# Expert results gathered by token, masks laid out input-first and multiplied in place, one early fill

**Profiler page.** One profiled execution on the slowest core, in us unless ns is written; L12 is line 12 of the kernel. 1 busy time (PEld: TensorE's weight loads), 2 busy tenths in 40 slices (PEclk: granted clock), 3 DMA queues, 4 the chain that ended last, 5 costly groups with the idle time before them and its releaser, 6 DMA issues. The chain is left out here.

```text
span 269.2 us, 3922 instructions
## 1 busy us (share of the span) xinstructions
PE 176.0 (65%) x1105; PEld 153.3 (57%) x1105; DVE 171.4 (64%) x466; ACT 95.0 (35%) x199; POOL 125.6 (47%) x151
## 2 busy tenths in 40 slices
PE   0389999579896820069989999957930598766000
PEld 0189986379685710048868887856720596655000
DVE  4844458737776880687898889857350299987300
ACT  1564556025556420064646735431400122311000
POOL 2410677107787773121310423641763057888760
PEclk9999999968999995557999999959555569999555
DMA  6999999474888311999993000310444999691110
GB/s 196 317 305 237 353 371 341 154 221 143 283 270 281 131 53 29 332 287 266 293 280 99 0 4 0 117 42 0 177 171 132 340 260 273 202 324 67 46 50 0
DMA packets 44394, 50.11 MB, mean 186 GB/s; under 512 B 3487, under 2 KB 41810, under 8 KB 44376
## 3 DMA queue, kind: packets, MB, share of 16 engines
q1 hardware_dynamic: 39256, 39.36, 50.7%
q0 software_dynamic: 5120, 10.54, 10.6%
HBM read 26.71 MB, written 27.36 MB: 201 GB/s over the span
## 5 line engine op out<-in xcount | busy, mean ns | idle before, releaser
L378 POOL DMA_INDIRECT rows_by_expert<-tok,row x32 | 31.8, 993 | 31.0 <-DMA rows_by_expert<-ones_f 13.7
L1038 PE MATMUL O<-w_exp,load_hi 128*128 (+1 forms) x128 | 38.1, 326 | 10.5 <-DVE load_lo L749 10.3
L543 ACT CAST load_hi<-XT 128x512 fp32r<-128x512 f32 x32 | 18.7, 587 | 67.8 <-PE XT L1024 67.8
L382 POOL DMA_INDIRECT out_x<-tok,ids x32 | 32.4, 1014 | 13.6 <-issue 7.2
L382 POOL DMA_INDIRECT results_by_token<-ys,ids x32 | 32.6, 1020 | 12.0 <-issue 7.1
L375 POOL TENSOR_TENSOR rstd<-var_eps,neg_half 128x4 f32<-128x4 f32 x12 | 12.6, 1047 | 54.3 <-DVE var_eps L641 54.2
L1038 PEld LDWEIGHTS O<-w_exp,load_hi 128*128 128x128 f32 x128 | 26.7, 208 | 14.7 <-issue 8.1
L1038 PE MATMUL O<-w_exp,load_lo 128*128 (+1 forms) x128 | 34.6, 299 | 0.0
L1024 PE MATMUL XT<-ident,xs 128*128 128x128 f32 x128 | 21.6, 300 | 19.1 <-DMA xs<-rows_by_expert 19.0
L749 DVE TENSOR_TENSOR load_lo<-XT,load_hi 128x512 fp32r<-128x512 f32 x32 | 21.9, 686 | 17.5 <-ACT load_hi L543 17.4
L1024 PEld LDWEIGHTS XT<-ident,xs 128*128 128x128 f32 x128 | 16.2, 154 | 20.9 <-DMA xs<-rows_by_expert 20.9
(11 more groups left out here) (142 smaller groups left out, 408.2 us busy)
## 6 DMA issues: line engine op xcount, KB each, us to landing
rows_by_expert<-ones_f SPq DMA_DIRECT2D x8, 1032.0 KB, 15.1
xs<-rows_by_expert SPq DMA_DIRECT2D x16, 516.0 KB, 4.4
mask_raw<-in_L_ffn_expert_masks SPq DMA_DIRECT2D x8, 512.0 KB, 5.0
rows_by_expert<-ones_f SPq DMA_DIRECT2D x4, 1024.0 KB, 15.4
tok<-rows_by_expert SPq DMA_DIRECT2D x4, 1024.0 KB, 7.6
tok<-in_L_attn_x SPq DMA_DIRECT2D x4, 512.0 KB, 5.7
mask_raw<-in_L_ffn_expert_masks SPq DMA_DIRECT2D x2, 1024.0 KB, 15.0
tok<-results_by_token SPq DMA_DIRECT2D x4, 512.0 KB, 5.6
```

The source lines that it names most:

```text
L378: pool.indirect_dma_start(xs_dram[L], bass.IndirectOffsetOnAxis(ap=row[:, t:t + 1], axis=0), tok[:, t, 0:ROW[L]], None, bounds_check=LAST_ ...
L382: pool.indirect_dma_start(result_rows[L], bass.IndirectOffsetOnAxis(ap=ids[:, b:b + 1], axis=0), src, None, bounds_check=TOKENS - 1, oob_i ...
L543: act.copy(xs_hi[:, b, :], XT[b][:, :]).then_inc(xt_out, 1)
L1038: ins = pe.matmul(O[b][:, s * D:(s + 1) * D], part[:, b, (s * KC + k) * P:(s * KC + k + 1) * P], w_exp[:, bass.ds(2 * q + s, 1), k, :].rea ...
```

**Timings so far.**

| what | before |
|---|---|
| median of 3 runs, us | 269.95 (268.38 to 271.85) |
| profiled execution, its span, us | 269.2 |
| PE / DVE / ACT / POOL busy, us | 176.0 / 171.4 / 95.0 / 125.6 |
| moved by DMA | 50.11 MB in 44394 packets |
| indirect transfers on POOL: scatter (L378) / results (L382) / output (L382) | 32 / 32 / 32 |
| their busy time, us | 31.8 / 32.6 / 32.4 |

**Reference program.**

```python
def ffn(x, weight, scale, expert_masks, router_w):      # 32 experts, top 1
    probs = softmax(x @ router_w.T)
    w_scaled = clip(round(weight / 0.5), -1, 1) * scale[:, None]
    out = zeros
    for e in range(32):
        y = x @ (w_scaled * expert_masks[e]).T
        out = where(argmax(probs) == e, y * max(probs), out)
    return out
def attn(x, Wv, Wg, bg, Wq, bq, Wo):
    store = (x @ Wv) * sigmoid(x @ Wg + bg) * s          # s = sqrt(1 - 0.95)
    mem = smear(store, 0.95)                             # scan along the sequence
    return (mem * sigmoid(x @ Wq + bq) * s) @ Wo
x = x + 0.5 * ffn(layernorm(x), ...)
x = x + attn(layernorm(x), ...)
x = x + 0.5 * ffn(layernorm(x), ...)
```

**Patch.**

- Results: each chunk of four experts is stored by one plain transfer into a table by expert; when all chunks are in, GpSimd gathers the results of each tile of tokens with the row numbers that the scatter used (16 indirect transfers), and VectorE adds them to x, after the second stage too. Rows then carry neither a token's number nor x nor its weight, so the second table, its fill and the loads of x by expert go.
- Masks: they are laid out on the host with inputs on the partitions, as are the base weight, the router and the attention weights. They land where the expert weights will stand and are multiplied in place, two experts in one operation. TensorE's transposes of masks, weight and router go, and the test for low bits takes a chunk of four experts at once.
- Transfers: the masks come from ScalarE's queue, two chunks ahead of everything, the others after the last group is normalised. The fill writes zeros, once, in four transfers with x's last two groups between them.
- The stages are unrolled.

The diff, cut to its core:

```diff
-    xs_dram = [nc.dram_tensor(f"rows_by_expert{L}", (E * P, ROW[L]), F32, kind="Internal").ap() for L in range(2)]
-    ys_dram = nc.dram_tensor("results_by_token", (TOKENS, D), F32, kind="Internal").ap()
+    xs_dram = nc.dram_tensor("rows_by_expert", (E * P, D), F32, kind="Internal").ap()
+    ys_dram = nc.dram_tensor("results_by_expert", (E * P, D), F32, kind="Internal").ap()
+    xs_fill = xs_dram.rearrange("(p c n) d -> p c (n d)", p=P, c=FILLS)          # FILLS = 4
 # sync
+            def load_rows(L, c):
+                if c >= 2:
+                    sp.wait_ge(xt_full, XT_EXP[L] + HALF * (c - 1))
+                b = c % 2
                 sp.dma_start(xs[:, b * CHUNK:(b + 1) * CHUNK, :],
+                             xs_tiles[:, c * CHUNK:(c + 1) * CHUNK, :]).then_inc(xs_in[b], 16)
+            def send_results(L, c):
+                b = c % 2
+                sp.wait_ge(y_out, PAIRS * L + HALF * (c + 1))
+                sp.dma_start(ys_tiles[:, c * CHUNK:(c + 1) * CHUNK, :],
+                             ys[:, b * CHUNK:(b + 1) * CHUNK, :]).then_inc(y_sent[b], 16)
+            def experts(L):
+                for c in range(CHUNKS):
+                    if c + 2 < CHUNKS:
+                        load_rows(L, c + 2)
+                    send_results(L, c)
+            load_x(0)
+            sp.dma_start(rT[:, :, :], router_T).then_inc(r_in, 16)
+            load_x(1)
+            sp.dma_start(w_nat[:, :, :], weight_T).then_inc(w_in, 16)
+            sp.dma_start(bias_in[:, :], bias).then_inc(b_in, 16)
+            sp.wait_ge(fill_done, 1)
+            for c in range(FILLS):
+                sp.dma_start(xs_fill[:, c], w_mask[:, E - CHUNK:E].rearrange("p e k d -> p (e k d)")).then_inc(filled, 16)
+                if c < 2:
+                    load_x(2 + c)
 ...
+            experts(1)
             rounds(1)
+            for u in range(TILES // 2):
+                sp.wait_ge(out_done, 2 * (u + 1))
+                sp.dma_start(out_rows[:, pair(u), :], xt[:, pair(u), :]).then_inc(stored, 16)
 # gpsimd
+            def take_tile(t, done):
+                pool.indirect_dma_start(yt[:, t, :], None, ys_dram,
+                                        bass.IndirectOffsetOnAxis(ap=row[:, t:t + 1], axis=0),
+                                        bounds_check=LAST_ROW, oob_is_err=False).then_inc(done, 16)
-            return_results(0)
+            all_sent(0)
             rounds(0)
+            take(0)
+            take(1)
             inv_std("A", 0, QA)
+            take(2)
             inv_std("A", 1, QA + 1)
+            take(3)
 ...
-            return_results(1)
+            all_sent(1)
+            rounds(1)
+            for g in range(GROUPS):
+                take(g)
 # scalar
+            def load_masks(c):
+                act.dma_start(w_mask[:, c * CHUNK:(c + 1) * CHUNK], masks_T[:, c * CHUNK:(c + 1) * CHUNK]
+                              ).then_inc(mask_in[c], 16)
+            for c in range(2):
+                load_masks(c)
             normalise_ffn(0, 0)
 ...
             normalise_ffn(0, 3)
+            for c in range(2, CHUNKS - 1):
+                load_masks(c)
             copy_T_ffn(0, 2)
             copy_T_ffn(0, 3)
+            act.wait_ge(filled, 16 * FILLS)
+            load_masks(CHUNKS - 1)
 # vector
-            def build_weight(e, b):
-                dve.wait_ge(mask_T, e + 1)
+            def build_weights(u):
+                dve.wait_ge(mask_tested, u // HALF + 1)
+                dve.tensor_tensor(w_exp[:, pair(u)].rearrange("p e k o -> p e (k o)"),
+                                  w_mask[:, pair(u)].rearrange("p e k o -> p e (k o)"),
+                                  w_qT[:, :, :].rearrange("p k o -> p (k o)").unsqueeze(1).to_broadcast([P, 2, KC * D]),
                                   ALU.mult).then_inc(w_ready, 1)
+            def add_ffn(L, g, done):
+                dve.wait_ge(half_done, 1 + GROUPS * L)
                 for j in range(J):
                     t = g * J + j
+                    if j % 2 == 0:
+                        dve.wait_ge(taken[t // 2], 2 * 16 * (L + 1))
+                    dve.scalar_tensor_tensor(out=xt[:, t, :], in0=yt[:, t, :], scalar=half_w[:, t:t + 1],
+                                             in1=xt[:, t, :], op0=ALU.mult, op1=ALU.add).then_inc(done, 1)
 ...
-            rounds(1)
             experts(1)
+            rounds(1)
+            for g in range(GROUPS):
+                add_ffn(1, g, out_done)
```

More of the change, by code:

```diff
@@ L42, with macaron_block @@
 AHEAD = 16
-def macaron_block(nc, x, wv, wg, bg, wq, bq, wo, weight, scale, masks, router, out):
+FLAG_TURN = 11
+def macaron_block(nc, x, att_w, bias, weight_T, scale, masks_T, router_T, out):
     B, S, D = x.shape
-    E = masks.shape[0]
+    E = masks_T.shape[1]
     TOKENS = B * S
@@ L90, in sems @@
             return [sem(name) for name in names]
+        with nc.sbuf_tensor("w_mask", [P, E, KC, D], F32) as w_mask:
+            pass
         w_exp = sb("w_exp", [P, E, KC, D], F32R)
[L94 to L102, removed]
+        ring = sb("ring", [P, TILES, D])
+        xs, ys, yt = ring[:, 0:BODY], ring[:, BODY:2 * BODY], ring
+        xf = sb("xf", [P, TILES, D])
+        xt = sb("xt", [P, TILES, D])
         xfT = sb("xfT", [P, KC, GT])
@@ L115, in macaron_block @@
         load = sb("load", [P, KC, GT])
-        low_bits = load[:, 0, 0:KC * D].bitcast(BF16).rearrange("p (b n) -> p b n", b=2)
+        low_bits = load[:, :, :].rearrange("p k t -> p (k t)").bitcast(BF16)
         load_hi = sb("load_hi", [P, KC, GT], F32R)
@@ L185, in macaron_block @@
         w_in, r_in, b_in, scale_in, att_in = sems("w_in", "r_in", "b_in", "scale_in", "att_in")
-        mask_in = sems("mask_in0", "mask_in1", "mask_in2", "mask_in3")
-        ids_set, cleared = sems("ids_set", "cleared")
+        mask_in = sems(*[f"mask_in{c}" for c in range(CHUNKS)])
+        fill_done, filled = sems("fill_done", "filled")
         iota_done, ident_done, ones_f_done, below_done = sems("iota_done", "ident_done", "ones_f_done", "below_done")
         ones_done, consts_done, neg_half_done = sems("ones_done", "consts_done", "neg_half_done")
[L190 to L193, removed]
+        bias_ready, low_done, quant_done = sems("bias_ready", "low_done", "quant_done")
+        wo_scaled, w_hi_done, w_lo_done = sems("wo_scaled", "w_hi_done", "w_lo_done")
+        mask_tested, w_ready = sems("mask_tested", "w_ready")
         ln = {k: {s: sem(f"ln{k}_{s}") for s in ("stats", "mv", "var", "rstd", "nmr", "xn")} for k in "FA"}
@@ L202, in macaron_block @@
         xs_in = sems("xs_in0", "xs_in1")
[L203 to L208, removed]
+        y_full, y_out = sems("y_full", "y_out")
+        y_sent = sems("y_sent0", "y_sent1")
+        turns, sp_turns = sems("turns", "sp_turns")
+        taken = sems(*[f"taken{u}" for u in range(TILES // 2)])
+        out_done, stored = sems("out_done", "stored")
         x1_done, x2_done = sems("x1_done", "x2_done")
@@ L212, in macaron_block @@
         ld_done, ld_hi_done, ld_lo_done, o_ready = sems("ld_done", "ld_hi_done", "ld_lo_done", "o_ready")
-        rd = [{s: sem(f"rounds{L}_{s}") for s in ("ids", "cur", "edge", "row", "scat", "row_free", "tile_free", "rows", "mask",
-                                                  "T", "xT", "w", "y", "yread", "yout", "back", "cleared")} for L in range(2)]
+        rd = [{s: sem(f"rounds{L}_{s}") for s in ("cur", "edge", "row", "scat", "row_free", "tile_free", "rows", "mask",
+                                                  "T", "xT", "w", "y", "yout", "back", "taken")} for L in range(2)]
         F, A = [("F", False)] * 2, [("A", True)] * 2
@@ L234, in macaron_block, with pair, sent, row_use @@
         LO_EXP = [lo_before(XT_EXP[L]) for L in range(2)]
-        Y_CREDIT, W_CREDIT, M_CREDIT = 2, 2, 2
         def tiles(g):
             return slice(g * J, (g + 1) * J)
[L240 to L249, removed]
+        def pair(u):
+            return slice(2 * u, 2 * u + 2)
+        def sent(L, n):
+            return 16 * (CHUNKS // 2 * L + n)
+        def row_use(L, q):
+            return 16 * (CHUNKS // 2 * L + q // BP + 1)
         def rounds_needed(eng, L):
@@ L259, in _ @@
         def _(sp):
[L260 to L267, removed]
@@ L278, in _ @@
[L278 to L292, removed]
@@ L319, in rounds @@
-                    sp.wait_ge(v["tile_free"], ROUNDS * E + 1)
[L320 to L326, removed]
-            sp.wait_ge(qT_full, 1)
-            sp.wait_ge(scattered, 16 * TILES)
-            load_rows(0, 0, 0)
-            load_rows(0, 1, 1)
-            next_masks(0, 1)
-            with sp.Fori(0, E // BODY - 1) as i:
-                for b in range(2):
-                    next_rows(0, 2 * i + b + 2, b)
-                    next_masks(i + 1, b)
@@ L356, in _ @@
-            for b in range(2):
-                sp.wait_ge(returned[b], 16 * E)
```

(200 more changed lines are left out.)

284 lines of the change are left out of this document (59 added, 225 removed).

**Outcome.** Slower: a run takes 3.0% more time than it did.

| | before | after |
|---|---|---|
| median, us | 269.35 (268.38 to 271.85, 4 runs) | 277.37 (275.43 to 278.37, 4 runs) |
| ratio | | 1.0304, 95% interval 1.024 to 1.0367 |
| span of the profiled execution, us | 269.2 | 275.7 |
| moved by DMA, MB / packets | 50.11 / 44394 | 43.64 / 26722 |

The account below looks back on a forecast made before the run. The prediction took GpSimd's indirect transfers to bound both expert stages. From 269.95 us, +13.5 (second stage), -4 (first stage) and -2 (start and shorter rows) gave 277.5; it took 276, range 264 to 285.

Parts of the forecast that it names:

- The main step: Second stage: gathers need every expert's result, so 16 of them stand behind the stage, 20.7 us.
- The second stage 13.5 us longer: Second stage, from rows in SBUF to the end: 72 us after the change against 58.4 before.
- first pair: Second stage, its beginning: about 5 us to the first pair of experts, an estimate.
- fifteen pairs: Second stage: 15 pairs of experts at 2.0 us each make 30 us.
- last results out: Second stage, behind the pairs: the last transfer out takes 4 us, like the row load.
- landing, add, store and end: Second stage, behind the last gather: landing 3.2 us, add 1, store 3, program's end 5.
- The first stage 4 us shorter, at 2.3 us a pair: First stage, to the next layer's first reciprocal deviation: about 55.5 us against 59.4, with VectorE still building weights.
- The gathers of the later groups: Behind the first stage: only four gathers count, 5.2 us; later ones hide behind the first group.
- the attention layer, taken as unchanged: Between the two expert stages: the attention stays as it was.
- About 1.5 us gained at the start, by an earlier fill: Start: scatters wait for the fill until 28.32 us; masks go ahead in longer pieces, about 1.5 us gained, uncertain.
- Rows half as long in the second scatter: 0.5 us gained: Second scatter: rows half as long give perhaps 0.5 us.
- The case in which the forecast would have turned to a faster kernel: Both stages' pairs at 1.6 us and the fill 4 us earlier: 259 us; chance of faster 0.14.

**Why the prediction was right.**

A slower kernel at 276 us was forecast, and 277.4 was measured. The main step held. That the time came out so close is luck: the errors of the other steps nearly cancelled.

- *The main step: gathers that need every expert's result can't be hidden in the stage, so 16 of them, some 20.7 us, stand behind the second stage.* This is the main cause of the measured outcome. In the changed kernel they run from 249.54 to 270.12 us, 20.6 us, and beside them run only the adds and stores of tiles already gathered. With the second stage's gathers moved inside it (they then read the first stage's results) the kernel took 258.1 us, 4.9% below the kernel before instead of 3.0% above, while the stage itself kept its 36 us. With plain loads in the gathers' place it took 266.0. Halving the indirect transfers didn't help: the stage with 32 inside it took 58.4 us to the end, the one with 16 behind it 67.3.
- *The second stage 13.5 us longer.* It is 8.9 longer (58.4 to 67.3). The terms in order, forecast and measured: first pair 5 and 5.3; fifteen pairs 30 and 30.6; last results out 4 and 5.3, to the first gather; gathers 20.7 and 20.6; and landing, add, store and end 12.2 and 5.6. The last is the mis-sized term. The 5 us of the program's end were read as time that follows the last transfer. They are GpSimd's drain, the instruction that closes its program: in the kernel before SyncE was through at 262.6 us and GpSimd's drain at 268.9. In the changed kernel the landing, the add and the store run beside that drain, and both are over at 275.3 to 275.4 us. Adding them one behind the other counted the end twice. Landing, add and store themselves took 5.2 us (270.1 to 275.3) where 7.2 were forecast.
- *The first stage 4 us shorter, at 2.3 us a pair.* It is 6.5 shorter: the pairs took 2.11 us (64.86 to 96.57 us for fifteen), 2.4 while VectorE still built weights and 1.8 behind that. The gathers of the later groups hid nearly all, as forecast: the attention layer, taken as unchanged, took 0.9 us more.
- *About 1.5 us gained at the start, by an earlier fill.* Wrong: 1.3 were lost. The step took the fill for the only bound, since the scatters waited for it before. The fill did land earlier, at 25.5 us instead of 27.3, but the rows came later. With two chunks of masks ahead of x, and x's last two groups between the fill's transfers, the first group's statistics began at 10.0 us instead of 4.4, the last group's at 20.6 instead of 11.5; and in VectorE's order no group is routed before the last group's statistics, so the first rows were ready at 28.6 us instead of 21.3. The bound went from the fill to the rows. With these masks issued later the first scatter came 4.5 us earlier, the second stage began 3.8 us earlier, and the kernel took 272.7 us, 0.6% above the kernel before. The masks explain about half of the last group's delay: without them its statistics still began at 16.2 us. The rest probably comes from x's new place between the fill's transfers, which was not tested.
- *Not forecast: the scatters of the first stage cost 4.0 us more.* They were taken as unchanged. But VectorE's builds of the weights now read masks and weight from SBUF, where the masks came from PSUM before, and they fall in the same 9 us as four of the scatters, which took 1.87 to 1.97 us instead of 0.97. With the weight copied to PSUM first, the one thing changed, none was stretched, and the last scatter ended 4.1 us earlier. The kernel before has one such case: beside a subtraction of two SBUF operands of 2.28 us one of its indirect transfers took 2.41 us (last section).
- *Rows half as long in the second scatter: 0.5 us gained.* From the last scatter to rows in SBUF it took 5.4 us instead of 7.4, so 2.0 were gained. The load of x by expert, which followed at once in the kernel before, went as well, and no run separates the two.

Summed, the forecast terms were +13.5, -4 and -2; measured, in the same three parts, the second stage gave +8.9, the first -6.5, and all else (+1.3 + 4.0 - 0.1 + 0.9 - 2.0) +4.1. The forecast time was right because the second stage was taken 4.6 too dear and the first 2.5 too slow, while the rest was 6.1 too good. The case in which the forecast would have turned to a faster kernel, pairs of 1.6 us in both stages and a fill 4 us earlier, did not arise: the pairs took 2.11 and 2.04 us, and the fill landed 1.8 us earlier. The profiled spans differ by 6.5 us, the medians by 8.0; the runs of the changed kernel lie 2.9 us apart.

**What to carry to other kernels.**

Before an indirect transfer is moved, ask what it has to wait for. A scatter by producer can leave as each result comes; a gather by consumer needs all of them, and half as many in series cost more than twice as many beside other work. A wait that ends last at the start names the present bound only: put 2 MB ahead of the next bound and that one takes over. And an end that a profile shows behind the last transfer may be an engine's drain, which other work can run beside.

**What the runs showed of the hardware.**

Indirect transfers of GpSimd took 0.5 to 1.4 us longer to issue beside VectorE operations of 1.15 us or more with both operands in SBUF. In the kernel before, VectorE and GpSimd:

```profile
99.08 2.28 DVE L891 TENSOR_TENSOR w_lo<-work,w_hi 128x2048 fp32r<-128x2048 f32 x1
```

```profile
98.52 0.97 POOL L382 DMA_INDIRECT results_by_token<-ys,ids  x1 [0.30 <-issue]
99.80 2.41 POOL L382 DMA_INDIRECT results_by_token<-ys,ids  x1 [0.30 <-issue]
```

In the changed kernel four scatters took 1.87 to 1.97 us beside eight such operations of 1.15 us (1.20 to 1.97 in the run with the masks issued later), and a gather that started 0.6 us before the end of the same subtraction took 1.52; with one operand in PSUM, and operations as long, scatters took 0.97 to 0.98. Beside short operations little was lost. In the changed kernel a gather ran beside four adds of 0.43 us, both operands in SBUF, and took 1.07 us instead of 1.00; in the second stage of the kernel before, transfers beside adds of 0.44 us took 0.97 to 1.24. The adds and the gather:

```profile
119.93 1.71 DVE L691 SCALAR_TENSOR_TENSOR xt<-ring,half_w,xt 128x256 f32<-128x256 f32 x4
```

```profile
119.99 1.07 POOL L322 DMA_INDIRECT ring<-results_by_expert,row  x1 [0.19 <-issue]
```

So the length of the operation seems to count too; no run varied it alone. The Trainium skill says on its page "SBUF — State Buffer", section "Who interferes with whom", that a VectorE instruction with two SBUF inputs contends with a GpSimd instruction that reads SBUF, and that one with at most one SBUF input, outside the two-port modes, does not; the long operations here agree with both halves (1.97 against 0.98 us). What in the issue of the transfer is held up no run here shows.

GpSimd's drain at the program's end ended 5.3 to 5.4 us after the record of its last indirect transfer, whether that was a gather or a scatter, and 7.9 us after it in the kernel before. It also took time with no transfer left to issue: 5.4 us in the run with the gathers moved inside, where it began 23 us after the last gather, and 4.0 us in the run with plain loads.
